# Four attention layers and a mixture of experts on one core: plain transposes, a host-turned context, a new place for subtracting the maxima, and routing in quarters

## The chip, the cores and the metric

One core of a Trainium2 chip runs the whole program in one launch. TensorE (PE) multiplies and transposes, VectorE (DVE) and ScalarE (ACT) read its results from PSUM, GpSimd (POOL) does elementwise work and issues the indirect DMAs, and SyncE (SP) issues the other DMAs. The metric is device time in microseconds, lower is better.

## The reference

The state is x, 64 batch items of 128 tokens by 128 features. Eight layers are added to it in turn. The first eight layers alternate cross-attention over a 120-row context and a feed-forward block; the last block holds a causal attention across the batch and a mixture of experts. Cut to what the change touches:

```python
for layer in (0, 1, 2, 3):                  # cross-attention, 16 heads of 8
    q, k, v = heads(layernorm(x) @ Wq.T + bq), heads(ctx @ Wk.T + bk), heads(ctx @ Wv.T + bv)
    p = softmax(q @ k.T * scale + bias_or_mask)       # layer 3: p = exp / (sum + 1e-6)
    x = x + merge(p @ v) @ Wo.T + bo                  # layer 3 has no Wo
    x = x + ffn[layer](layernorm(x))                  # Hadamard, convolution, 8 experts, ...
# last block, on h = layernorm(x):
h = h + causal_attention(ln1(h))                      # attention 4, 128 keys
u = ln2(h)
top_p, top_i = top_k(softmax(u @ router), 2)          # 8 experts, top 2
slot = expert * cap + position_in_expert              # position = running count over tokens
exp_in[slot] = u                                      # "dealing"
moe[token] += top_p * expert_ffn(exp_in)
x = x + h + moe
```

The position in an expert's list is a running count over all 8192 tokens (in the kernel, over 64 columns of 128 tokens).

## The kernel before

The five attentions (0 to 4) are one function per engine, run 64 times, once per batch item; SBUF tiles have two buffers, and the semaphores' counts set the order. There is no planner: every engine's order is the order in which its `body(I, has)` is written. Four bodies make one turn of a hardware loop. In body I, PE works on several items at once:

- `scores_by_key` of item I (lines 548 and 555): keys by queries into four PSUM banks, with mask or bias. In its middle stands `turn_max` (line 531), which transposes the row maxima of item I; ACT copies them to `mT` (line 913).
- `turn_out` of item I-2 (line 596): the divided outputs are transposed. It waits for `o_ready` from DVE.
- `less_max` of item I (line 565): subtracts the maxima in PSUM. ACT's two `exps` (line 928) wait for it.
- `scores_by_query` of item I+1, half 0 (lines 520 and 525): queries by keys, from which DVE takes the maxima. It waits for `k_ready`, which DVE's `keys` (line 1270) gives.
- `project_out` (601), `project_v` (500), `turn` (482 for the state, 484 for the context), `values` (579), then `scores_by_query` half 1 (520, 525), `project` (494, 495) and `by_row` (589), which brings the value sums and the denominators back to one row per token with a 128 by 72 selection matrix.

DVE's body is: `divide` of item I-2 (1321, 1323), `keys` of item I+1 (1270), two `maxima` (1289) after half 0, `add_out` (1340), `values_in` (1280), statistics (1196), two `maxima` after half 1, `max_parts` (1307, 1309). SP's body loads the context (line 318) and the mask two items ahead once the item's context has been transposed (`T_ready`), in attention 0 it also sends the bias out (348) and loads it back four times replicated (358).

The last stage (`moe`) adds the attention's output in groups of four columns, takes statistics of all 64 columns, normalises (ACT 1092, DVE 1596 and 1598), transposes and multiplies by the router (PE 871, 874), then routes all 64 columns at once on DVE (1607 to 1649): two picks, a running count in six doubling steps, slots. Only then does POOL start the dealing, 128 indirect DMAs (line 1806), one for each column and choice. The experts (PE 834 to 852) start when all are dealt. POOL's `add_hidden` (1790) adds h to x beside DVE's additions.

## Time and profile before

| what | us |
|---|---|
| median of 3 runs | 3541.54 |
| lowest and highest | 3540.31, 3547.58 |
| profiled execution, its own time | 3540.87 |
| span in the profile | 3539.0 |
| PE busy | 2904.4 (82%) |
| DVE busy | 2114.8 (60%) |
| ACT busy | 1634.9 (46%) |
| POOL busy | 763.6 (22%) |
| chain that ended last | PE 74%, DVE 9%, issue 6%, POOL 4% |

The profile is of one execution; the 1.9 us between its own time and its span lie before the first and after the last instruction. Busy time is the time in which an engine had an instruction in flight. Shares of the whole span mix stages with different limits: the attentions and feed-forward blocks fill the first 2900 us, the last 640 us belong to the mixture of experts, and in 167 us of these (3020 to 3187) PE, ACT and DVE do nothing. The mean granted TensorE clock is 0.905 of full speed.

### The profile page before, as it was taken

The numbers are of one execution on the slowest core, as the hardware profiler recorded it, in microseconds if no ns is written. First come the engines' busy times: TensorE is split into PE (matmuls) and PEld (weight loads), VectorE is DVE, ScalarE is ACT, GpSimd is POOL, SyncE is SP. The second block draws the span as 40 slices with busy tenths as digits, with TensorE's granted clock in tenths as the row PEclk, the third lists the DMA queues.
The fourth block names the chain that finished last, engine by engine and source line by source line (L and its number), as shares of the span: only waits on it lengthen the run. The fifth ranks groups of instructions, "written<-read, shape, count | busy, mean of one in ns | idle before, by whom it ended". The sixth has DMA issues, their size and how long they took to land.

```text
span 3539.0 us, 125769 instructions
## 1 busy us (share of the span) xinstructions
PE 2904.4 (82%) x47718; PEld 2003.9 (57%) x47719; DVE 2114.8 (60%) x6147; ACT 1634.9 (46%) x3518; POOL 763.6 (22%) x1063
## 2 busy tenths in 40 slices
PE   2999986799998998999988699991999974009994
PEld 2777765577773445777744466661666654006773
DVE  5666659677766775777743577776677756102223
ACT  4555554465553334565643355556555544002331
POOL 1333310233330000000001222220000003674553
PEclk9999995799999998999989799995999995559997
DMA  7332323212240000000000111121000020112214
GB/s 204 75 77 72 76 63 111 51 45 48 47 132 1 0 0 14 9 10 9 10 1 0 23 18 19 18 65 56 19 20 20 20 60 6 45 34 77 69 45 154
DMA packets 245521, 161.47 MB, mean 46 GB/s; under 512 B 102868, under 2 KB 219386, under 8 KB 244358
## 3 DMA queue, kind: packets, MB, share of 16 engines
q1 hardware_dynamic: 236166, 145.71, 15.5%
q0 software_dynamic: 9216, 13.88, 1.2%
q8 instruction: 91, 1.49, 0.2%
q14 instruction: 48, 0.39, 0.0%
HBM read 107.93 MB, written 56.82 MB: 47 GB/s over the span
## 4 chain that ended last, share of the span: by engine, by line
PE 74%; DVE 9%; issue 6%; POOL 4%; ACT 2%; SPq 2%; DMA 1%; ACTq 0%; DVEq 0%; POOLq 0%
PE ps L579 9%; PE ps L555 9%; PE ps L520 6%; PE ps L525 6%; PE ps L722 5%; PE ps L842 4%; PE ps L852 4%; PE ps L548 4%; POOL slots L1806 3%; PE ps L494 3%; PE ps L589 3%; PE ps L601 3%; PE ps L565 3%; PE ps L500 2%; PE ps L596 2%
## 5 line engine op out<-in xcount | busy, mean ns | idle before, releaser
L1289 DVE TENSOR_REDUCE negmax<-ps 128x4 f32<-128x480 f32 (+1 forms) x1280 | 790.1, 659 | 465.8 <-PE ps L525 450.8
L928 ACT ACTIVATE ex<-ps 120x1024 f32<-120x1024 f32 (+1 forms) x640 | 620.3, 1021 | 70.5 <-PE ps L565 43.3
L555 PE MATMUL ps<-qk 32*120 32x128 f32 (+1 forms) x10240 | 448.2, 291 | 0.0
L1750 POOL TENSOR_SCALAR ffb<-ffb 128x480 bf16<-128x480 int32 (+1 forms) x128 | 232.4, 1816 | 678.2 <-PE ps L565 557.6
L555 PEld LDWEIGHTS ps<-qk 32*120 32x120 f32 (+1 forms) x10240 | 339.1, 183 | 21.7
L579 PE MATMUL ps<-ex,vpad 120*32 120x128 f32 (+1 forms) x10240 | 348.3, 277 | 0.9 <-DVE qk L1323 0.9
L579 PEld LDWEIGHTS ps<-ex,vpad 120*32 120x32 f32 (+1 forms) x10240 | 261.6, 110 | 53.0 <-issue 48.3
L1108 ACT ACTIVATE ex<-ps 128x512 f32<-128x512 f32 x160 | 95.6, 597 | 385.0 <-PE ps L842 385.0
L913 ACT COPY mT<-ps 128x128 bf16<-128x128 bf16 x320 | 85.2, 266 | 373.4 <-PE ps L531 373.4
L1270 DVE SCALAR_TENSOR_TENSOR qk<-ps,cols,cpack 128x480 f32<-128x480 f32 (+1 forms) x320 | 228.7, 715 | 43.5 <-ACT qk L907 43.5
L525 PE MATMUL ps<-qk 32*128 32x480 bf16 (+1 forms) x1280 | 250.3, 388 | 0.0
L1758 POOL TENSOR_TENSOR x<-x,rows 128x128 f32 (+1 forms) x192 | 87.3, 455 | 711.2 <-ACT xn L938 397.7
L907 ACT ACTIVATE qk<-ps,qbias 128x128 f32<-128x128 f32 x320 | 117.7, 368 | 195.2 <-PE ps L495 195.2
L520 PE MATMUL ps<-ffb,identb 32*32 32x480 bf16 x3072 | 153.8, 375 | 54.2 <-DVE qk L1270 37.6
L589 PE MATMUL ps<-cpack,qk 128*128 128x72 f32 x1280 | 185.0, 267 | 7.0 <-ACT qk L923 7.0
L1816 POOL DMA_INDIRECT z<-h_all,z_row x160 | 155.5, 972 | 157.3 <-DVE pick_c L1662 107.7
L923 ACT COPY qk<-ps 128x256 f32<-128x256 f32 x320 | 119.2, 373 | 148.2 <-PE ps L579 147.8
L722 PE MATMUL ps<-h_all,xqT 128*128 128x512 f32 x384 | 184.6, 617 | 0.0
L482 PE MATMUL ps<-cpack,xn 128*128 128x128 f32 x320 | 89.4, 279 | 112.2 <-DMA xn<-u_dram 68.6
L834 PE MATMUL ps<-cpack,h_all 128*128 128x128 f32 x160 | 24.7, 280 | 186.7 <-DMA h_all<-slots 186.7
L589 PEld LDWEIGHTS ps<-cpack,qk 128*128 128x128 f32 x1280 | 169.9, 193 | 11.3 <-ACT qk L923 11.3
L494 PE MATMUL ps<-xcT,wm 128*128 128x128 f32 x640 | 158.9, 331 | 2.5 <-ACT xcT L902 2.2
(226 smaller groups left out, 5205.6 us busy)
## 6 DMA issues: line engine op xcount, KB each, us to landing
ffb<-b_dram SPq DMA_DIRECT2D x256, 90.0 KB, 2.2
ctx_sb<-in_ctx SPq DMA_DIRECT2D x256, 60.0 KB, 1.8
ffb<-in_mask SPq DMA_DIRECT2D x256, 60.0 KB, 1.9
slots<-xw SPq DMA_DIRECT2D x1, 10560.0 KB, 30.9
h_all<-slots SPq DMA_DIRECT2D x40, 264.0 KB
z<-xw SPq DMA_DIRECT2D x1, 8192.0 KB, 24.8
b_dram<-bparts SPq DMA_DIRECT2D x64, 90.0 KB, 1.8
w_sb<-in_L_W SPq DMA_DIRECT2D x2, 2048.0 KB, 10.0
```

The lines of the kernel that those rows point to most:

```text
L494: pe.matmul(front[:, 0:P], wm[:, 0, :], xcT[:, j, 0:P], start=True, stop=True)
L520: pe.matmul(a_ps[c][32 * m:32 * m + 32, 0:HG * nk], identb[of, of], bc(bias4(j)[of, m, :], HG), start=True, stop=False, skip_group_check=True)
L525: pe.matmul(a_ps[c][:, 0:HG * nk], high(qs[of, j, :]), high(kblk[of, j, 0:HG * nk]), start=False, stop=True, skip_group_check=True).then_i ...
L555: pe.matmul(bank(g)[:, k * P:(k + 1) * P], kblk[of, j, k * nk:(k + 1) * nk], qs[of, j, :], start=False, stop=False, skip_group_check=True)
L579: mm = pe.matmul(pv_ps[of, b * P:(b + 1) * P], vpad[0:nk, j, 2 * k + b, of], ex[0:nk, j, h * P:(h + 1) * P], start=b == 0 and k == 0, stop ...
L589: mm = pe.matmul(tr_ps[:, b * 72:b * 72 + 72], pv_sb[:, j, b * P:(b + 1) * P], pick9, start=True, stop=True)
L722: mm = pe.matmul(ps[:, j, :], xqT[:, j, tap:tap + P], wconv[:, tap, :], start=False, stop=tap == 2)
L928: act.activation(ex[0:nk, j, c * 1024:(c + 1) * 1024], b_ps[c][0:nk, :], ACT.Exp).then_inc(S["e_ready"], 1)
L1270: dve.scalar_tensor_tensor(kblk[:, j, 0:HG * nk].rearrange("p (a n) -> p a n", a=HG), bc(front[:, P:P + nk], HG), cols[:, 2 * s + 1:2 * s ...
L1289: dve.tensor_reduce(negmax[:, j, HG * g:HG * g + HG], a_ps[g % 2][:, 0:HG * nk].rearrange("p (a n) -> p a n", a=HG), AX.X, ALU.max, negate ...
L1750: pool.tensor_scalar(mask4[:, j, :, :].rearrange("p c n -> p (c n)"), raw[:, j, :, :].rearrange("p c n -> p (c n)"), 0.0, MASKED, ALU.is_e ...
L1816: pool.indirect_dma_start(z, bass.IndirectOffsetOnAxis(z_row[:, b, j:j + 1], 0), y_out[:, b, j, :], None, bounds_check=NZ - 1, oob_is_err= ...
```

## The change

1. `by_row` uses two plain transposes (128 by 128) in place of two products with the 128 by 72 selection matrix; the results lie 16 columns apart, and DVE reads them so.
2. The host hands the context over transposed. In attentions 0 to 3 PE no longer transposes it, ACT copies 128 columns in place of 248, and the context's loads wait for both projections (`vproj_ready`, `proj_ready`) of the item whose buffer they overwrite.
3. In PE's body `turn_max` leaves the middle of `scores_by_key` and stands right behind `turn_out`; `scores_by_query` half 0 of the next item now precedes `less_max`. The wait for `o_ready` stands ahead of both transposes, in attention 3 too. On ACT the copy of the transposed state moves between the two exponentials.
4. The last stage runs four times over 16 columns: addition, statistics, normalisation, logits, routing (a running total is carried from quarter to quarter, and the running count takes four doubling steps). POOL deals a quarter's 32 indirect DMAs as soon as it is routed. Adding h to x goes from POOL to DVE, behind the routing.

```diff
...
@@ -180,9 +181,9 @@
-        mT_ps = ps[:, 0, 0:64].bitcast(BF16)
+        mT_ps = ps[:, 7, P:P + 64].bitcast(BF16)
-        pv_ps, oT_ps, tr_ps = back[:, 0:2 * P], back[:, 0:P], back[:, 2 * P:2 * P + NH * (DH + 1)]
+        pv_ps, oT_ps, tr_ps = back[:, 0:2 * P], back[:, 0:P], back[:, 2 * P:4 * P]
...
@@ -369,7 +372,12 @@
                 def reload(I):
 
                     i = num(I)
-                    sp.wait_ge(S["T_ready"], nth("T_ready", s, i))
+                    if s == 4:
+                        sp.wait_ge(S["T_ready"], nth("T_ready", s, i))
+                    else:
+                        sp.wait_ge(S["vproj_ready"], nth("vproj_ready", s, i))
+                        sp.sem_inc(S["sp_step"], 1)
+                        sp.wait_ge(S["proj_ready"], nth("proj_ready", s, i))
                     sp.sem_inc(S["sp_step"], 1)
                     if s in (1, 3):
                         sp.wait_ge(S["bias_ready"], nth("bias_ready", s, i))
...
@@ -476,22 +484,20 @@
-                        pe.wait_ge(S[f"ctx_in{j}"], nth_dma("ctx_in0", s, t))
-                    mm = pe.transpose(front[:, 0:P], xn[:, j, :], ident)
-                    if s < 4:
-                        mm = pe.transpose(front[:, P:P + NC], ctx_sb[:, j, :], ident[0:NC, 0:NC])
-                    mm.then_inc(S["T_ready"], 1)
+                    pe.transpose(front[:, 0:P], xn[:, j, :], ident).then_inc(S["T_ready"], 1)
                 def kv_src(j):
-                    return xcT[:, j, 0:P] if s == 4 else xcT[:, j, P:P + NC]
+                    return xcT[:, j, :] if s == 4 else ctxT[:, j, :]
                 def project(I):
+                    if s < 4:
+                        pe.wait_ge(S[f"ctx_in{j}"], nth_dma("ctx_in0", s, t))
...
@@ -548,8 +554,6 @@
                     for k in range(HG):
-                        if k == 2:
-                            turn_max(I)
                         for g in range(NG):
@@ -586,13 +590,11 @@
                     for b in range(2):
-                        mm = pe.matmul(tr_ps[:, b * 72:b * 72 + 72], pv_sb[:, j, b * P:(b + 1) * P], pick9,
-                                       start=True, stop=True)
+                        mm = pe.transpose(tr_ps[:, b * P:(b + 1) * P], pv_sb[:, j, b * P:(b + 1) * P], ident)
                 def turn_out(I):
-                    pe.wait_ge(S["o_ready"], nth("o_ready", s, num(I)))
                 def project_out(I):
...
@@ -604,12 +606,16 @@
                     now, done, last, nxt, far = I, item(I, -2), item(I, -1), item(I, 1), item(I, 2)
                     if has(0):
                         scores_by_key(now, not has(-1))
-                    if has(-2) and s != 3:
-                        turn_out(done)
+                    if has(-2):
+                        pe.wait_ge(S["o_ready"], nth("o_ready", s, num(done)))
+                        if s != 3:
+                            turn_out(done)
+                    if has(0):
+                        turn_max(now)
+                    if has(1):
+                        scores_by_query(nxt, False, 0)
                     if has(0):
                         less_max(now)
-                    if has(1):
-                        scores_by_query(nxt, False, 0)
                     if has(-2) and s != 3:
                         project_out(done)
                     if has(0):
@@ -619,10 +625,8 @@
                     if has(2):
                         turn(far)
                     if has(-1):
-                        if has(-2):
-                            pe.wait_ge(S["o_ready"], nth("o_ready", s, num(done)))
-                            if s != 3:
-                                pe.wait_ge(S["oT_ready"], nth("oT_ready", s, num(done)))
+                        if has(-2) and s != 3:
+                            pe.wait_ge(S["oT_ready"], nth("oT_ready", s, num(done)))
                         values(last)
                     if has(1):
                         scores_by_query(nxt, False, 1)
...
@@ -818,13 +824,15 @@
                     turn_back(t)
 
             def moe():
-                turn_all_moe()
-
-                pe.wait_ge(S["route_dve"], 1)
-                pe.matmul(ps[:, 6, :], trib[:], selbf, start=True, stop=True)
-                pe.matmul(ps[:, 7, :], onesb[:], selbf, start=True, stop=True).then_inc(S["route_pe"], 1)
+                for c in range(NQ):
+                    logits(c)
+                    of = ps[:, 4 + c % 2, :]
+                    pe.wait_ge(S["route_dve"], c + 1)
+                    pe.matmul(of[:, P:2 * P], trib[:], selbf[:, 0:P], start=True, stop=True)
...
@@ -898,8 +909,7 @@
-                    w = P if s == 4 else P + NC
-                    act.copy(xcT[:, j, 0:w], front[:, 0:w]).then_inc(S["xcT_ready"], 1)
+                    act.copy(xcT[:, j, :], front[:, 0:P]).then_inc(S["xcT_ready"], 1)
@@ -947,9 +957,10 @@
                     if has(0):
                         exps(I, 0)
-                        exps(I, 1)
                     if has(2):
+                    if has(0):
+                        exps(I, 1)
                     if has(-1):
                     if has(3):
...
@@ -1576,77 +1591,98 @@
             def moe():
+                for c in range(NQ):
+                    part = slice(c * QB, (c + 1) * QB)
+                    for t in range(c * QB // 4, (c + 1) * QB // 4):
+                    chain[0] += QB
...
+                    link(dve.tensor_tensor(a1, ve, vo, ALU.add))
+                    link(dve.tensor_tensor(a2, me, mo, ALU.subtract))
...
+                    for t in range(c * QB // 4, (c + 1) * QB // 4):
...
+                    pick(lg, m1, q0)
+                    link(dve.scalar_tensor_tensor(q1, q0, MASKED, lg, ALU.mult, ALU.add))
+                    pick(q1, m2, q2)
+                    link(dve.tensor_tensor(sel, q0, q2, ALU.add))
+                    dve.tensor_tensor(m2, m2, m1, ALU.subtract).then_inc(S["route_dve"], 1)
+                    dve.wait_ge(S["route_dve"], c + 1)
+                    dve.sem_inc(S["route_act"], 1)
...
+                    link(dve.tensor_copy(q1, total))
+                    while k < QB:
+                        link(dve.tensor_tensor(new[:, k:, :], old[:, k:, :], old[:, :QB - k, :], ALU.add))
+                        link(dve.tensor_copy(new[:, 0:k, :], old[:, 0:k, :]))
...
+                    link(dve.tensor_tensor(new, new, bc(run_before, QB), ALU.add))
+                    link(dve.tensor_tensor(run_before, run_before, old[:, QB - 1, :], ALU.add))
...
+                    for n, chosen in enumerate((q0, q2)):
+                        link(dve.tensor_copy(slot_of[:, n, part], top))
+                    dve.wait_ge(S["route_act"], 2 * c + 2)
...
+                    dve.sem_inc(S["routed"], 1)
+
+                for t in range(NB // 4):
+                    dve.tensor_tensor(at4(x, t), at4(x, t), at4(h_all, t), ALU.add).then_inc(S["x_added"], 4)
...
@@ -1781,14 +1818,6 @@
                             settled()
                             pool.tensor_copy(work[:, j, 0:P], at(h_all, 4 * t + j)).then_inc(S["f_cp"], 1)
 
-            def add_hidden():
-
-                with pool.Fori(0, NB // 4) as t:
-                    pool.wait_ge(S["y_added"], t + 1)
-                    for j in range(4):
-                        i = 4 * t + j
-                        pool.tensor_tensor(at(x, i), at(x, i), at(h_all, i), ALU.add).then_inc(S["x_added"], 1)
-
             def blanks():
 
                 pool.wait_ge(S["stage_go"], GO[10])
@@ -1800,8 +1829,9 @@
             def deal():
 
                 pool.wait_ge(S["cleared"], 32)
-                pool.wait_ge(S["routed"], 1)
                 for i in range(NB):
+                    if i % QB == 0:
+                        pool.wait_ge(S["routed"], i // QB + 1)
                     for c in range(2):
                         pool.indirect_dma_start(slots, bass.IndirectOffsetOnAxis(slot_of[:, c, i:i + 1], 0), xw[:, i, :],
                                                 None, bounds_check=NE * CAP - 1, oob_is_err=False
```

The order on PE in one turn of attention 0, from one `by_row` to the next half of the queries' scores, before. The names are the tiles written and read: `mparts` the maxima, `qk` with `cpack` an output or value sums to be turned, `ffb` the bias, `mT` the turned maxima.

```order
L589 MATMUL ps<-cpack,qk 128x72 x2
L548 MATMUL ps<-identb,ffb 120x4x32 x48
L555 MATMUL ps<-qk 120x128 x8
L530 ISA
L531 MATMUL ps<-identb,mparts 128x128
L555 MATMUL ps<-qk 120x128 x8
L596 MATMUL ps<-cpack,qk 128x128
L565 MATMUL ps<-mT,selb 120x128 x16
L513 REGISTER_ALU
L515 REGISTER_ALU
L520 MATMUL ps<-ffb,identb 32x480 x8
L525 MATMUL ps<-qk 128x480 x2
```

And the same place of the changed kernel:

```order
L593 MATMUL ps<-cpack,qk 128x128 x2
L554 MATMUL ps<-identb,ffb 120x4x32 x48
L559 MATMUL ps<-qk 120x128 x16
L598 MATMUL ps<-cpack,qk 128x128
L536 ISA
L537 MATMUL ps<-identb,mparts 128x128
L521 REGISTER_ALU
L526 MATMUL ps<-ffb,identb 32x480 x8
L531 MATMUL ps<-qk 128x480 x2
L569 MATMUL ps<-mT,selb 120x128 x16
L603 MATMUL ps<-wm,oT 128x128
```

The sixteen products with `mT` (line 565, now 569) have moved from ahead of the queries' scores to behind them, and so to between half 0 and half 1; the key products are no longer split.

POOL in the last stage, before:

```order
L1806 DMA slots<-xw,slot_of 20480x132 [waits routed,cleared]
L1806 DMA slots<-xw,slot_of 20480x132 x127
L1816 DMA z<-h_all,z_row 16384x128 [waits m_y,m_pick]
```

And after, where one block of 128 has become four of 32, each with a wait of its own:

```order
L1836 DMA slots<-xw,slot_of 20480x132 [waits routed,cleared]
L1836 DMA slots<-xw,slot_of 20480x132 x31
L1836 DMA slots<-xw,slot_of 20480x132 [waits routed]
L1836 DMA slots<-xw,slot_of 20480x132 x31
L1836 DMA slots<-xw,slot_of 20480x132 [waits routed]
L1836 DMA slots<-xw,slot_of 20480x132 x31
```

## Rows read from the trace of the kernel before

**Rows 1.** timeline of PE, attention 1: start us, us, engine line op, operands, count [idle before]

```profile
707.70 0.44 PE L565 MATMUL ps<-mT,selb 32*120 32x128 bf16 x16
708.07 0.40 PE L520 MATMUL ps<-ffb,identb 32*32 32x480 bf16 x8
...
709.25 0.27 PE L482 MATMUL ps<-cpack,xn 128*128 128x128 f32 x1
709.36 0.27 PE L484 MATMUL ps<-cpack,ctx_sb 120*128 120x120 f32 x1
709.56 1.08 PE L579 MATMUL ps<-ex,vpad 120*32 120x128 f32 x32
710.57 0.39 PE L520 MATMUL ps<-ffb,identb 32*32 32x480 bf16 x8
...
711.75 0.57 PE L589 MATMUL ps<-cpack,qk 128*128 128x72 f32 x4
712.25 0.44 PE L548 MATMUL ps<-identb,ffb 32*120 32x128 bf16 x16
```

**Rows 2.** timeline of DVE, the same stretch of attention 1

```profile
704.84 1.22 DVE L1289 TENSOR_REDUCE negmax<-ps 128x4 f32<-128x480 f32 x2
...
706.89 0.71 DVE L1270 SCALAR_TENSOR_TENSOR qk<-ps,cols,cpack 128x480 f32<-128x480 f32 x1
708.82 1.22 DVE L1289 TENSOR_REDUCE negmax<-ps 128x4 f32<-128x480 f32 x2 [1.22 <-PE ps L525]
```

**Rows 3.** timeline of PE, attention 3

```profile
2108.55 0.40 PE L520 MATMUL ps<-ffb,identb 32*32 32x480 bf16 x8 [0.53 <-DVE qk L1270]
```

**Rows 4.** timeline of DVE, attention 3

```profile
2107.39 0.71 DVE L1270 SCALAR_TENSOR_TENSOR qk<-ps,cols,cpack 128x480 f32<-128x480 f32 x1
```

**Rows 5.** timeline of PE, attention 4

```profile
2886.49 0.40 PE L565 MATMUL ps<-mT,selb 32*128 32x128 bf16 x16
2886.83 0.41 PE L520 MATMUL ps<-causal,identb 32*32 32x512 bf16 x8
```

**Rows 6.** timeline of DVE, attention 4

```profile
2885.76 0.74 DVE L1270 SCALAR_TENSOR_TENSOR qk<-ps,cols,cpack 128x512 f32<-128x512 f32 x1
```

**Rows 7.** line 531 (one per batch item) in 400 us of attention 0

```profile
100.00:500.00 400.00, 13.10 (x57) 5.47 (x57) 1.00 0.30 74
```

**Rows 8.** timeline of SP's DMA queue, attention 0

```profile
303.27 1.75 SPq L358 DMA_DIRECT2D ffb<-b_dram  x4
305.74 0.36 SPq L318 DMA_DIRECT2D ctx_sb<-in_ctx  x1
306.43 0.38 SPq L348 DMA_DIRECT2D b_dram<-bparts  x1
```

**Rows 9.** line 358, the bias loads of attention 0: issue to landing

```profile
DMA to landing us min/median/max: 1.9/2.2/3.3
```

**Rows 10.** timeline of DVE, last stage up to the routing

```profile
2912.17 0.69 DVE L1582 TENSOR_TENSOR h_all<-h_all,xw  x1 [9.77 <-DMA xw<-y_dram]
...
2945.42 0.51 DVE L1173 TENSOR_TENSOR t<-stats 128x64 f32<-128x64 f32 x1
...
2950.45 0.69 DVE L1596 TENSOR_TENSOR ex<-ex,rows 128x512 f32<-128x512 f32 x1 [1.81 <-ACT ex L1092]
...
2988.39 0.69 DVE L1596 TENSOR_TENSOR ex<-ex,rows 128x512 f32<-128x512 f32 x1 [1.10 <-ACT ex L1092]
...
2993.39 0.69 DVE L1607 TENSOR_REDUCE t<-ps 128x64 f32<-128x512 f32 x1 [3.14 <-PE ps L874]
```

**Rows 11.** line 1806, the dealing: duration ns min/median/max, first and last start us

```profile
L1806 POOL DMA_INDIRECT slots<-xw,slot_of x128: 971/972/1186, 3019.9 to 3185.0; - x128
```

**Rows 12.** groups by line, DVE: busy us, mean ns of one | idle before

```profile
L1323 DVE TENSOR_TENSOR qk<-ps,rec 128x128 f32<-128x128 f32 x320 | 93.2, 291 | 11.0
...
L1309 DVE TENSOR_TENSOR mparts<-negmax,mparts 128x16 bf16<-128x16 f32 x256 | 44.6, 174 | 8.8
```

**Rows 13.** line 1790, POOL's additions beside DVE's: duration ns min/median/max

```profile
L1790 POOL TENSOR_TENSOR x<-x,h_all x64: 447/449/932, 2913.1 to 2945.8; - x64
```

195 lines of the change are left out of this document (100 added, 95 removed).

## The prediction

> **What bounds the kernel now.** I first split the span by stages: up to 2900 us the five attentions, each 64 items of about 6.5 to 7 us, hold most of the time; from 2912 us the last stage runs alone. Then I read the timelines of PE and DVE side by side for one item of an attention, because an average busy share (PE 82%) does not say which wait ends last.
>
> In attention 1 PE has no gap, so it looks like the bound. Yet the item closes a second ring, over DVE, that is as long. Call Q0 the start of the half 0 of the queries' scores (708.07) and Q1 that of half 1 (710.57) [rows 1]. The ring is: Q0 to Q1 2.50 us; Q1 to the start of DVE's two maxima 0.75 (708.82 less 708.07, the same two steps at half 0); maxima to the start of `keys` 2.05 (706.89 less 704.84); `keys` to the next Q0 1.18 (708.07 less 706.89) [rows 1, 2]. Sum 6.48. In attention 3 PE stands idle 0.53 us before Q0 and waits for `keys`, with 1.16 from the start of `keys` to Q0 [rows 3, 4]: there the ring is the bound already. In attention 4 the last step is 1.07 (2886.83 less 2885.76) [rows 5, 6]. So a step of 1.07 to 1.16 is what the handover costs at least, and attention 1 has only about 0.1 us of slack. Anything put between Q0 and Q1 lengthens the ring, and anything taken from PE outside it is worth that slack at most.
>
> In the last stage the reader is to see a chain: DVE adds and takes statistics from 2912.17, normalises from 2950.45, routes from 2993.39 [rows 10]; POOL's dealing starts at 3019.9 and its last of 128 DMAs at 3185.0 [rows 11]. Nothing else runs in those 165 us.
>
> **The attentions, part by part.** The moved subtraction (line 565) takes 0.34 to 0.37 us up to the next instruction (2886.49 to 2886.83; 707.70 to 708.07) [rows 1, 5]. It stood between `keys` and Q0, hidden under the wait; now it stands between Q0 and Q1. I take 0.34. The context's transpose leaves that same stretch: 709.25 to 709.36, 0.11 us [rows 1]. New Q0 to Q1 in attentions 1 and 2: 2.50 + 0.34 - 0.11 = 2.73. The ring: 2.73 + 0.75 + 2.05 + 1.07 = 6.60, against 6.48: +0.12, so +8 us over 64 items, in each of the two. Attention 3 has the whole +0.23, less 0.05 as its handover can shrink from 1.16 towards 1.07: +0.18, or +12 us. Attention 4 never had a context transpose and has no slack: +0.34, or +22 us.
>
> The plain transposes in `by_row` lie outside Q0 to Q1. Before, they take 0.50 us (711.75 to 712.25); a pair of transposes takes 0.31 (709.25 to 709.56) [rows 1]. These 0.19 us, and whatever the unsplit key products save, come from PE's time and turn into waiting for `o_ready` and `k_ready`: I count them at nothing in attentions 1 to 4. If the ring were not there they would count in full (a rival below). The new wait for `o_ready` ahead of both transposes has queued behind it Q0 itself; but `divide` ends before `keys` does on DVE, so `k_ready` comes last. What is turned and copied in between (0.11 + 0.27 us of transposes, 0.27 of ACT's copy) must be there by Q0 + 0.64; I count that at nothing, and price it as a rival. The copy of the turned state between the exponentials keeps `add_out` on DVE ahead of `values_in`; had it stayed behind both, the later exponentials would have held up DVE.
>
> Attention 0 has more key products, 57 items in 400 us, 7.0 each [rows 7]. The ring allows 6.6. But SP's queue is now late: the context load waits for `project_v`, which ends about Q0 + 1.7 (the start of `turn` is Q0 + 1.18 [rows 1], now 0.34 later, and a product still drains), and the bias out and back stand behind it. From the rows: 0.3 to the context load, 0.7 to the bias out, 0.7 to the first load back (305.74 to 306.43 is such a step), 1.4 to the last of four (1.75 less one) [rows 8], 1.9 to 2.2 to land [rows 9], 0.2 to wake PE: 1.7 + 0.3 + 0.7 + 0.7 + 1.4 + 2.05 = 6.85, to 7.1 with the wake and the slower landing. Before, the load back waited for the subtraction alone (303.27 is its start) and was never late. I take 6.87 against 7.0: -8 us; the ends are -25 (6.6) and +6 (7.1).
>
> Attentions together: -8 + 8 + 8 + 12 + 22 = +42 us. Ends: -5 (attention 0 at the ring, and 0.05 less per item elsewhere) and +70 (subtraction at 0.37, handover at 1.16, attention 0 at 7.1). The start of a stage, where PE now turns the state before the context has landed, I leave in the range: a few us of gain at most.
>
> **The last stage.** One quarter on DVE: additions and statistics (2945.42 - 2912.17) / 4 = 8.3. From there to the first normalised group 5.0 for 64 columns [rows 10]; with 16 columns the eight small instructions shrink, 4.2. Three further groups at (2988.39 - 2950.45) / 15 = 2.53: 7.6. From the last group to the first pick 5.0 [rows 10]. Routing: some 30 instructions of 128 columns or near at 0.29 plus 0.03 between, 9.6, and 15 small ones at 0.17 plus 0.03, 3.0 [rows 12], and 0.5 of waiting for PE's counts: 13.1. Sum 38.2. Routing all at once took 26.5 (to 3019.9) [rows 10, 11], so the four cost 26 us more DVE time, but only the first lies on the path. Dealing starts at 2912.2 + 38.2 = 2950.4 in place of 3019.9: 69.5 earlier. A quarter's dealing takes 165.1 / 4 = 41.3 us, over 38.2, so POOL does not wait again. DVE's additions of h (16 at about 0.7) end well before the dealing does. I take off 3.5 us for POOL being slowed by DVE: -66 us, ends -70 and -45.
>
> Here the trace has a warning: beside DVE's additions one of POOL's took between 447 and 932 ns [rows 13], 33.2 us for 64 or 1.16 times the least. No row shows dealing beside DVE. The Trainium skill (SBUF — State Buffer, Who interferes with whom) says that a DVE instruction with two SBUF inputs contends with a GpSimd instruction that reads SBUF, by an exclusive lock. By that rule each such DVE instruction could stop the dealing for its whole length.
>
> **Sum.** 3540.87 + 42 - 66 = 3517; the profiled execution is 0.7 us under the median, so 3517.5, forecast 3517, or 0.7% faster.
>
> **Rivals.**
> (a) PE's time counts in full, since PE is the busiest engine. Then 256 x 0.11 + 320 x 0.19 = 89 us come off with no loss from the move: 3541 - 89 - 66 = 3386. For it: no gaps in attention 1. Against it: the gap before Q0 in attention 3 and the ring's sum. The Trainium skill (Perfetto Trace Analysis, Identifying the Most-Contended Engine) says to optimise the busiest engine first; the idle time before Q0 in attention 3 speaks against reading it so here. 5%.
> (b) Slower, by the dealing: DVE's two-input instructions stop POOL. Per quarter 4 + 8 of 0.69 and some 20 of 0.29, 14 us, in three quarters, and 11 us of additions of h: 53 us if each blocks for its length. 3517 + 53 = 3570. It decides the sign from 24 us, that is when nearly half of that time blocks. For it rows 13, against it that an indirect DMA holds POOL for 972 ns mostly in its own code. 8%.
> (c) The turned maxima reach `less_max` late, since transposes and ACT's copy now follow `o_ready`: PE waits 0.2 us or more between Q0 and Q1, at 320 items 64 us: 3581. I find about 0.2 us to spare. 5%.
> (d) The quarters bring nothing, since DVE takes over 41.3 us for each and the dealing waits three times. At 45 us: the first starts 7 later and three gaps of 4 add up: -66 + 7 + 11 = -48, still 3535. It is inside the range.
>
> **How the numbers follow.** My forecast, with its ends, has 82%. Low: -5 and -70 would be 3466, but both ends at once are unlikely; I put 3485. High: +70 and -45 would be 3566; the likeliest case's own range ends at 3545, and to take in part of (b) and (c) I go to 3552. What the measurement can tell from no change is 0.2%, 7 us. Faster by more: four fifths of the 82% and more, and (a): 0.80. Within: 0.07. Slower: 0.13, (b), (c) and the upper end.
>
> **What would show it.** Right: in attentions 1 to 4 Q0 to Q1 about 0.23 longer (0.34 in attention 4), a wait of PE for `keys` before Q0 in every item, periods of 6.60, 6.60, 6.62 and 6.77 in the plain items; in attention 0 the scores' wait for the bias loads; dealing from about 2950 plus what the attentions added, with gaps under 0.4 us between the quarters. Wrong: periods near 6.1 with PE full (a), a dealing longer than 175 us (b), a wait of line 565's successor for ACT's copy (c). The forecast fails if the attentions lose more than 66 us or gain.

## The result and the profile after

| | before | changed |
|---|---|---|
| median, us | 3540.23 | 3524.41 |
| lowest and highest of 8 runs | 3539.12, 3547.58 | 3519.9, 3533.71 |
| profiled execution | 3540.87 | 3525.29 |
| span in the profile | 3539.0 | 3523.3 |

The ratio is 0.9954, with an interval of 0.9943 to 0.9964: the change makes the kernel faster by 0.45%, 15.8 us. That is small, but clear of the noise. The forecast was 3517 with a range of 3485 to 3552.

To see where the time went, both traces were cut at ACT's copies of the turned maxima, of which each attention has 64, one per item. From the first to the last copy are 63 intervals:

| us | att. 0 | att. 1 | att. 2 | att. 3 | att. 4 | last copy to end of span |
|---|---|---|---|---|---|---|
| before | 438.5 | 411.5 | 413.4 | 410.2 | 410.9 | 647.1 |
| changed | 470.5 | 408.3 | 411.1 | 422.0 | 425.6 | 583.1 |
| difference | +32.0 | -3.2 | -2.3 | +11.8 | +14.7 | -64.0 |
| forecast | -8 | +8 | +8 | +12 | +22 | -66 |

The attentions lose 53.0 us between these copies (forecast +42), the last stage gains 64.0. The rest of the difference of the spans, 15.7 us less, lies in the stages between, which end 4.7 us sooner.

A total over 63 intervals mixes three things: the items in the middle, the first and last few, and items in which TensorE's granted clock fell to half (last section). The items in the middle, without the stretches of low clock, take on average (the median for each of the four places in a turn of the hardware loop, then their mean; in brackets the plain item, the median of all):

| us | att. 0 | att. 1 | att. 2 | att. 3 | att. 4 |
|---|---|---|---|---|---|
| before | 6.99 | 6.51 (6.47) | 6.55 (6.47) | 6.54 (6.43) | 6.53 (6.46) |
| changed | 7.24 | 6.51 (6.44) | 6.58 (6.48) | 6.66 (6.55) | 6.74 (6.64) |
| forecast, plain item | 6.87 | (6.60) | (6.60) | (6.62) | (6.77) |

The stretches of low clock come on top: about 16 us in attention 0, 6.6 in attention 3 and 3.4 in attention 4, together some 26 of the 53.0.

PE works less and is idle more. From the page of the changed kernel, busy us, share and instructions of each engine (before: PE 82%):

```profile
PE 2743.3 (78%) x46829; PEld 1889.7 (54%) x46829; DVE 2155.4 (61%) x6318; ACT 1559.4 (44%) x3530; POOL 738.0 (21%) x999
```

The waits of PE in the changed kernel: line waited at and what for, us in total, times, longest.

```profile
PE ps L526 <- DVE qk L1285: 115.6, 191, 1.4
PE ps L842 <- DMA h_all<-slots: 82.0, 1, 82.0
...
PE ps L526 <- DMA ffb<-b_dram: 60.4, 52, 6.4
```

Line 526 is the first product of `scores_by_query` (520 before), 1285 is `keys` (1270), 842 the first product of an expert. PE now waits 82 us for the dealt slots, 187 before. The two waits at line 526 are where the attentions stand still: one for `keys`, one for the bias loads, most of it (54.0 us) in attention 0.

The timeline of PE over one item of attention 1 in the changed kernel (start, us, instruction, idle before it), which answers to [rows 1]; line 569 is the subtraction of the maxima, 593 `by_row`, 598 `turn_out`, 603 `project_out`:

```profile
713.75 0.33 PE L598 MATMUL ps<-cpack,qk 128*128 128x128 f32 x1 [0.41 <-DVE qk L1338]
...
714.62 0.40 PE L526 MATMUL ps<-ffb,identb 32*32 32x480 bf16 x8 [0.49 <-DVE qk L1285]
714.95 0.39 PE L531 MATMUL ps<-qk 32*128 32x480 bf16 x2
714.96 0.60 PE L569 MATMUL ps<-mT,selb 32*120 32x128 bf16 x16
715.49 0.49 PE L603 MATMUL ps<-wm,oT 128*128 128x128 f32 x2
...
716.03 0.27 PE L489 MATMUL ps<-cpack,xn 128*128 128x128 f32 x1
716.23 1.08 PE L583 MATMUL ps<-ex,vpad 120*32 120x128 f32 x32
717.24 0.40 PE L526 MATMUL ps<-ffb,identb 32*32 32x480 bf16 x8
...
718.43 0.38 PE L593 MATMUL ps<-cpack,qk 128*128 128x128 f32 x2
718.74 0.44 PE L554 MATMUL ps<-identb,ffb 32*120 32x128 bf16 x16
```

and DVE beside it, answering to [rows 2]:

```profile
713.61 0.71 DVE L1285 SCALAR_TENSOR_TENSOR qk<-ps,cols,cpack 128x480 f32<-128x480 f32 x1
715.37 1.22 DVE L1304 TENSOR_REDUCE negmax<-ps 128x4 f32<-128x480 f32 x2 [1.05 <-PE ps L531]
```

The reader is to see three things. PE has a gap where it had none: 0.41 before `turn_out` and 0.49 before Q0. Q0 to Q1 is 717.24 less 714.62 = 2.62, against 2.50 before: longer by 0.12, not by 0.23. And `keys` to Q0 is 1.01, shorter than the 1.07 that the prediction took for the least. By_row's pair takes 0.31 (718.43 to 718.74) in place of 0.50, as worked out.

Attention 3, timeline of PE (answers to [rows 3]) and of DVE ([rows 4]):

```profile
2037.21 0.40 PE L526 MATMUL ps<-ffb,identb 32*32 32x480 bf16 x8 [0.71 <-DVE qk L1285]
2037.55 0.60 PE L569 MATMUL ps<-mT,selb 32*120 32x128 bf16 x16
2039.61 0.40 PE L526 MATMUL ps<-ffb,identb 32*32 32x480 bf16 x8
```

```profile
2036.06 0.71 DVE L1285 SCALAR_TENSOR_TENSOR qk<-ps,cols,cpack 128x480 f32<-128x480 f32 x1
```

Attention 4, the same two views ([rows 5, 6]):

```profile
2608.93 0.41 PE L526 MATMUL ps<-causal,identb 32*32 32x512 bf16 x8 [0.57 <-DVE qk L1285]
...
2611.58 0.41 PE L526 MATMUL ps<-causal,identb 32*32 32x512 bf16 x8
```

```profile
2607.84 0.74 DVE L1285 SCALAR_TENSOR_TENSOR qk<-ps,cols,cpack 128x512 f32<-128x512 f32 x1
```

PE waits for `keys` before Q0 in 57, 59 and 55 items of attentions 2, 3 and 4. In attention 1 it stands before Q0 in 61, and for 47 of these the profile names no engine. In attentions 3 and 4 `keys` to Q0 is 1.15 and 1.09, Q0 to Q1 2.40 and 2.65, where before it is 2.27 and 2.43.

Attention 0 is the surprise. SP's DMA queue there (answers to [rows 8]), the landing times of the bias loads ([rows 9]), and PE:

```profile
305.11 0.35 SPq L321 DMA_DIRECT2D ctxT<-in_ctxT  x1
305.78 0.37 SPq L351 DMA_DIRECT2D b_dram<-bparts  x1
306.35 1.75 SPq L361 DMA_DIRECT2D ffb<-b_dram  x4
```

```profile
DMA to landing us min/median/max: 2.1/2.4/4.0
```

```profile
303.17 0.39 PE L526 MATMUL ps<-ffb,identb 32*32 32x480 bf16 x8 [0.98 <-DMA ffb<-b_dram]
304.36 0.38 PE L506 MATMUL ps<-wm,ctxT 128*120 128x128 f32 x2
...
310.64 0.40 PE L526 MATMUL ps<-ffb,identb 32*32 32x480 bf16 x8 [1.23 <-DMA ffb<-b_dram]
```

Line 506 is `project_v`, 321 the context load, 351 and 361 the bias out and back. One turn of this loop is 310.64 less 303.17 = 7.47 us: Q0 to the context load 1.94, to the bias out 0.67, to the first load back 0.57, and from there to the next Q0 4.29. This turn is one of the longer ones: over the middle items the medians are 1.94, 0.67, 0.63 and 3.99, and 7.25 for the turn.

The last stage, DVE (answers to [rows 10]); line 1602 adds y, 1627 normalises, 1640 picks:

```profile
2961.05 0.69 DVE L1602 TENSOR_TENSOR h_all<-h_all,xw 128x512 f32<-128x512 f32 x1 [9.30 <-DMA xw<-y_dram]
...
2967.19 0.18 DVE L1612 TENSOR_TENSOR t<-stats 128x16 f32<-128x16 f32 x1
...
2970.97 0.69 DVE L1627 TENSOR_TENSOR ex<-ex,rows 128x512 f32<-128x512 f32 x1 [1.71 <-ACT ex L1101]
...
2978.04 0.69 DVE L1627 TENSOR_TENSOR ex<-ex,rows 128x512 f32<-128x512 f32 x1 [1.05 <-ACT ex L1101]
...
2983.03 0.29 DVE L1640 TENSOR_REDUCE t<-ps 128x16 f32<-128x128 f32 x1 [3.50 <-PE ps L885]
...
2995.72 0.69 DVE L1602 TENSOR_TENSOR h_all<-h_all,xw 128x512 f32<-128x512 f32 x1 [0.15 <-DVE xw L1681]
```

and the dealing, duration in ns (min/median/max), first and last start (answers to [rows 11]):

```profile
L1836 POOL DMA_INDIRECT slots<-xw,slot_of x128: 971/972/1503, 2996.6 to 3169.1; - x128
```

A quarter takes 2995.72 less 2961.05 = 34.7 us on DVE, not 38.2. The dealing begins right behind the first, at 2996.6, and runs without a wait for DVE: its gaps are 0.3 us, but for one of 3.0 that the kernel before has too. But it takes 172.5 us in place of 165.1.

### The profile page after: what moved, and what is told of

Its sections match the earlier page's. It is cut to its first block, busy times and chain, and to the rows that moved or that the text cites. A ratio compares the mean times of both kernels' runs of the same rounds, so it can differ in the third digit from the quotient of the medians.

```text
span 3523.3 us, 123502 instructions
## 1 busy us (share of the span) xinstructions
PE 2743.3 (78%) x46829; PEld 1889.7 (54%) x46829; DVE 2155.4 (61%) x6318; ACT 1559.4 (44%) x3530; POOL 738.0 (21%) x999
## 3 DMA queue, kind: packets, MB, share of 16 engines
q8 instruction: 89, 1.46, 0.2%
## 4 chain that ended last, share of the span: by engine, by line
PE 50%; DVE 19%; issue 13%; SPq 5%; DMA 5%; POOL 4%; ACT 2%; DVEq 1%; ACTq 0%; POOLq 0%
PE ps L583 8%; PE ps L526 6%; DVE negmax L1304 6%; PE ps L728 5%; PE ps L531 5%; PE ps L850 4%; PE ps L860 4%; DVE qk L1285 4%; DMA ffb<-b_dram 4%; POOL slots L1836 3%; PE ps L569 3%; PE ps L603 3%; PE ps L506 2%; SPq L361 2%; DVE rec L1336 2%
## 5 line engine op out<-in xcount | busy, mean ns | idle before, releaser
L938 ACT ACTIVATE ex<-ps 120x1024 f32<-120x1024 f32 (+1 forms) x640 | 659.9, 1033 | 371.5 <-PE ps L569 371.5
L559 PE MATMUL ps<-qk 32*120 32x128 f32 (+1 forms) x10240 | 362.2, 280 | 0.0
L583 PE MATMUL ps<-ex,vpad 120*32 120x128 f32 (+1 forms) x10240 | 358.7, 282 | 2.4 <-issue 1.5
L559 PEld LDWEIGHTS ps<-qk 32*120 32x120 f32 (+1 forms) x10240 | 316.7, 186 | 0.0
L583 PEld LDWEIGHTS ps<-ex,vpad 120*32 120x32 f32 (+1 forms) x10240 | 269.1, 112 | 57.8 <-issue 54.2
L1836 POOL DMA_INDIRECT slots<-xw,slot_of x128 | 132.0, 1031 | 619.8 <-DVEq L1682 578.4
L569 PE MATMUL ps<-mT,selb 32*120 32x128 bf16 (+1 forms) x5120 | 191.4, 225 | 1.8 <-ACT mT L923 1.8
L489 PE MATMUL ps<-cpack,xn 128*128 128x128 f32 x320 | 90.1, 282 | 111.0 <-DMA xn<-u_dram 68.4
L526 PEld LDWEIGHTS ps<-ffb,identb 32*32 32x32 bf16 x3072 | 48.1, 88 | 215.5 <-issue 215.0
L1713 DVE TENSOR_TENSOR h_all<-ps,pick_c 128x512 f32<-128x512 f32 x40 | 27.7, 691 | 218.7 <-PE ps L860 218.7
```

Of the source, the lines that this page charges most:

```text
L526: pe.matmul(a_ps[c][32 * m:32 * m + 32, 0:HG * nk], identb[of, of], bc(bias4(j)[of, m, :], HG), start=True, stop=False, skip_group_check=True)
L559: pe.matmul(bank(g)[:, k * P:(k + 1) * P], kblk[of, j, k * nk:(k + 1) * nk], qs[of, j, :], start=False, stop=False, skip_group_check=True)
L569: mm = pe.matmul(bank(g)[:, k * P:(k + 1) * P], selb[of, k, 0:nk], mT[of, j, :], start=False, stop=True, skip_group_check=True)
L583: mm = pe.matmul(pv_ps[of, b * P:(b + 1) * P], vpad[0:nk, j, 2 * k + b, of], ex[0:nk, j, h * P:(h + 1) * P], start=b == 0 and k == 0, stop ...
L938: act.activation(ex[0:nk, j, c * 1024:(c + 1) * 1024], b_ps[c][0:nk, :], ACT.Exp).then_inc(S["e_ready"], 1)
L1836: pool.indirect_dma_start(slots, bass.IndirectOffsetOnAxis(slot_of[:, c, i:i + 1], 0), xw[:, i, :], None, bounds_check=NE * CAP - 1, oob_i ...
```

## The experiments

My theory had three parts: the move of the subtraction lengthens the ring over DVE; attention 0 loses by SP's queue; the last stage's gain is its own and stands apart. The expectations speak of 62 intervals where there are 63; their figures are those of the tables here. Each row below is a kernel's profile cut as above.

| us | median | ratio to before, interval | att. 0 | att. 1 | att. 2 | att. 3 | att. 4 | dealing |
|---|---|---|---|---|---|---|---|---|
| before | 3540.2 | | 438.5 | 411.5 | 413.4 | 410.2 | 410.9 | 165.1 |
| changed | 3524.4 | 0.9954 (0.9943 to 0.9964) | 470.5 | 408.3 | 411.1 | 422.0 | 425.6 | 172.5 |
| e4 quarters alone | 3474.6 | 0.9814 (0.9798 to 0.983) | 438.5 | 411.5 | 413.2 | 410.7 | 410.9 | 172.4 |
| f1 plain turns alone | 3521.1 | 0.9943 (0.9926 to 0.9959) | 426.8 | 410.3 | 408.9 | 411.4 | 410.3 | 165.0 |
| f2 context alone | 3513.8 | 0.9926 (0.9908 to 0.9944) | 431.9 | 403.4 | 406.8 | 404.2 | 411.1 | |
| e1 bias first | 3472.6 | 0.9804 (0.9787 to 0.982) | 415.2 | 409.2 | 415.8 | 424.1 | 423.5 | 172.4 |
| e2 move undone | 3459.9 | 0.9776 (0.9754 to 0.9799) | 451.3 | 401.0 | 402.1 | 407.6 | 410.4 | |
| e3 both | 3429.3 | 0.9691 (0.9675 to 0.9708) | 420.4 | 399.2 | 402.0 | 407.8 | 410.2 | 172.4 |
| g1 move in attention 0 | 3420.1 | 0.966 (0.9647 to 0.9674) | 414.7 | 400.4 | 400.9 | 412.4 | 410.0 | 172.4 |

**e1, the bias ahead of the context in SP's queue.**

```diff
                 def body(I, has):
-                    if has(3):
-                        reload(item(I, 1))
                     if s == 0:
                         if has(3):
                             bias_out(item(I, 3))
                         if has(2):
                             bias_back(item(I, 2), True)
+                    if has(3):
+                        reload(item(I, 1))
```

> The changed kernel, but in attention 0 SP sends the bias out and fetches it back before it waits for project_v and loads the next context. Theory A (attention 0 lost 32 us because the bias stands in SP's queue behind the context load): PE's wait for the bias loads ahead of the queries' scores (0.98 to 1.23 us per item, 60 us in all) goes, attention 0's 62 intervals shrink from 470 us to 418 to 440 us, the time from 3524 to about 3487 (3475 to 3500). Rival B (the loss comes from the longer ring over DVE and the stretches of low clock that it brings, and the wait for the DMA only takes the place of another): attention 0 stays within 10 us of 470, the time above 3510.

Measured 3472.6, 51.8 us less than the changed kernel, of which attention 0 gives 55.3 (470.5 to 415.2). Theory A, and by more than the 30 to 52 us that it expected of the attention; the time lies just under its range of 3475 to 3500 too. Not all of the 55.3 us is the wait itself: the seven stretches of low clock in attention 0, about 16 us, are gone as well. The queue and PE in e1, the same stretch:

```profile
304.16 1.76 SPq L361 DMA_DIRECT2D ffb<-b_dram  x4
306.31 0.35 SPq L321 DMA_DIRECT2D ctxT<-in_ctxT  x1
306.98 0.37 SPq L351 DMA_DIRECT2D b_dram<-bparts  x1
```

```profile
303.04 0.40 PE L526 MATMUL ps<-ffb,identb 32*32 32x480 bf16 x8 [0.38 <-issue]
...
309.47 0.40 PE L526 MATMUL ps<-ffb,identb 32*32 32x480 bf16 x8 [0.19 <-issue]
```

The loads back now leave 1.12 us after Q0 (304.16 less 303.04), not 3.18 (306.35 less 303.17), and Q0 waits for no DMA. The item shown takes 6.43, the middle items 6.65 on average. Two lines moved in SP's program were worth more than three times what the whole change had brought.

**e2, the move undone.** On PE the order of before stands again, with the other three parts kept; ACT's copy of the turned state is behind both exponentials again.

```diff
+                        if k == 2:
+                            turn_max(I)
...
                     if has(-2) and s != 3:
                         turn_out(done)
                     if has(0):
-                        turn_max(now)
-                    if has(1):
-                        scores_by_query(nxt, False, 0)
-                    if has(0):
                         less_max(now)
+                    if has(1):
+                        scores_by_query(nxt, False, 0)
```

> The changed kernel with the move alone undone: on PE the maxima turned among the key products, the subtraction before the queries' scores again, ACT's copy of the turned state after both exponentials; context turned on the host, plain transposes and quarters stay. Theory A (the move lengthens the ring over DVE by the subtraction): the ring is that of before less the context's 0.11 us between the halves: attentions 1 to 3 at about 404 us per 62 intervals (after: 408, 411, 422), attention 4 at 411 (after 426), attention 0 a little shorter than 470 since the subtraction releases the bias's buffers earlier: 3524 less 45 = 3479 (3465 to 3495). Rival B (the move pays for itself, since without it PE stands still for ACT's copies of the turned maxima and outputs): 3524 or more.

Measured 3459.9, 64.5 us less than the changed kernel. The attentions give 19.2, 7.3, 9.0, 14.4 and 15.2, together 65.1: the move costs all of it, and with SP's queue as it is it pays in no attention (g1 below has the exception). The time went beyond theory A's lower end of 3465. Rows of PE and of DVE in attention 1 of e2 (line 571 is the subtraction):

```profile
716.30 0.44 PE L571 MATMUL ps<-mT,selb 32*120 32x128 bf16 x16
716.67 0.40 PE L526 MATMUL ps<-ffb,identb 32*32 32x480 bf16 x8
719.07 0.40 PE L526 MATMUL ps<-ffb,identb 32*32 32x480 bf16 x8
```

```profile
715.60 0.71 DVE L1285 SCALAR_TENSOR_TENSOR qk<-ps,cols,cpack 128x480 f32<-128x480 f32 x1
```

Q0 to Q1 is 2.40, against 2.62 with the subtraction in between: the subtraction costs 0.22 there, although ahead of Q0 it takes 0.37 up to the next instruction. `keys` to Q0 is 1.07 in place of 1.01. So the move's price on the ring is 0.22 - 0.06 = 0.16 us in a plain item of attention 1, or 10 us in 63 intervals. Measured with SP's order mended in both (e1 less e3) are 10.0 in attention 1, 13.8 in 2, 16.3 in 3 and 13.3 in 4; in 3 and 4 the handover does not shrink, and some 6 of their us together are stretches of low clock, of which e1 has more.

**e3, both edits.**

> Both edits: the move undone, and in attention 0 the bias ahead of the context in SP's queue. Theory A of both: 3479 less some 40 us = 3440 (3425 to 3465), attention 0 at about 425 us. Rival B (both edits take away the same waiting): no better than the better of the two alone.

Measured 3429.3, near the forecast of 3440. The edits don't take away the same waiting in attentions 1 to 4. In attention 0 they do so in part: 470.5 becomes 415.2 by e1, 451.3 by e2, 420.4 by both.

**e4, the quarters alone,** on the kernel before (the last stage's part of the diff, unchanged).

> The kernel before with the last stage in quarters alone. Theory A (the last stage gains 64 us by itself, and what the attentions lose is owed to the other parts): 3540 less 64 = 3476 (3470 to 3482), dealing at about 1031 ns each as in the changed kernel. Rival B (the last stage's gain depends on the attentions' change, or the quarters cost something in the attentions too): over 3490.

Measured 3474.6, that is 65.7 us less than before on the same chip (3540.3), and the attentions are those of before to within 0.5 us. The forecast had -66. The part stands alone.

**f1, plain transposes alone,** on the kernel before: the part of the diff on `by_row`, `tr_ps`, `divide` and `pick9`.

> The kernel before with plain transposes in by_row alone. Theory A (they save PE 0.19 us per item, which counts only where the ring over DVE is not the bound, that is in attention 0): attention 0 438.5 less 12 = 426 us, the others within 2 us of 411, 413, 410, 411; 3540 less 12 = 3528. Rival B (PE's time counts everywhere): each attention 12 us shorter, 3480.

Attention 0 gained 11.7 us, the forecast of theory A; attentions 1, 3 and 4 changed by -1.2, +1.2 and -0.6. Attention 2 gained 4.5, outside the 2 us of theory A. The time fell by 19.7 us in place of 12 (interval 14 to 26). The traces say where the difference lies. In attentions 1 and 2 the plain item shrank from 6.47 to 6.37 us, in attentions 3 and 4 by at most 0.03. Two items of f1's attention 1, PE and DVE:

```profile
704.31 0.40 PE L519 MATMUL ps<-ffb,identb 32*32 32x480 bf16 x8
...
710.68 0.39 PE L519 MATMUL ps<-ffb,identb 32*32 32x480 bf16 x8
```

```profile
709.61 0.71 DVE L1268 SCALAR_TENSOR_TENSOR qk<-ps,cols,cpack 128x480 f32<-128x480 f32 x1
```

The item takes 710.68 less 704.31 = 6.37, and `keys` to Q0 is 1.07, where it was 1.18 before. PE's saving of 0.19 counted until the handover had reached its least, that is by 0.10: just the slack that the prediction had given attention 1. In attention 1's total it is hidden by the last two intervals, 7.8 and 9.7 us in place of 6.5 and 6.3; the granted clock fell there for 3.4 us. So theory A holds for attentions 0, 3 and 4. In 1 and 2 PE was the bound before, with the ring 0.10 us behind it.

**f2, the host-turned context alone,** with SP's order of e1.

> The kernel before with the context turned on the host alone, and in attention 0 the bias ahead of the context load in SP's queue. Theory A (0.11 us leave the stretch between the halves and so the ring): attentions 1 and 2 some 7 us shorter (404, 406), attention 3 shorter by 0 to 7, attention 4 as before, attention 0 some 7 us shorter: 3540 less 25 = 3515. Rival B (the copy of the context that ACT no longer makes gives more than PE's transpose; ACT's copy of the turned state shrinks and project starts sooner): over 40 us, under 3500.

Attentions 0 to 3 gained 6.6, 8.1, 6.6 and 6.0 us, about 63 x 0.11 = 6.9 each, and attention 4, which has no context, nothing. Measured 3513.8, 26.9 us less (expected 25). That is theory A's size. Attention 3 shows its mechanism: Q0 to Q1 is 2.17 in place of 2.27, with the handover at 1.15 in both. In attentions 1 and 2 the handover stays at 1.17, so there the 0.11 us came off PE's own chain.

The three parts by themselves give -65.7 - 19.7 - 26.9 = -112.3; e3, which holds all three, gives -111.0. They add up, to within intervals of several us each: none hides another by much.

**f4, more two-input work on DVE beside the dealing.**

```diff
+                for t in range(64):
+                    link(dve.tensor_tensor(nrm4[:, t % 2, :, :], at4(xT_all, t % 16), at4(xT_all, (t + 1) % 16), ALU.add))
```

> Both edits of e3 (3429 us), and behind DVE's 16 additions of h 64 more instructions of the same size (128x512 f32, two inputs in SBUF, into scratch) beside the dealing. Theory A (DVE's instructions with two SBUF inputs slow the dealing's instructions from 1.0 to 1.5 us): some 45 us of them, a third of which the dealing loses: dealing 15 us longer than in e3, 3444. Rival B (the dealing is slowed by something else that happens beside it, such as its own DMA traffic): dealing as in e3.

**f5, the same with one input.**

```diff
+                for t in range(64):
+                    link(dve.tensor_scalar(nrm4[:, t % 2, :, :], at4(xT_all, t % 16), 1.0, None, ALU.add))
```

> The same with 64 additions of a constant, with one input in SBUF (128x512 f32). Theory A (it is the second input that matters): dealing as in e3, within 2 us, 3429. Rival B (any work of DVE in SBUF slows the dealing): as much longer as in f4.

**f3, without the additions of h.**

```diff
-                for t in range(NB // 4):
-                    dve.tensor_tensor(at4(x, t), at4(x, t), at4(h_all, t), ALU.add).then_inc(S["x_added"], 4)
```

> Both edits of e3, with DVE's 16 additions of h to x left out of the computation. Theory A (of the 7.4 us by which the dealing grew from 165.1 to 172.5, the part beside these additions is 0.52 us on each of about 6 instructions): dealing 172.4 less 3 = 169.4 us, 3426. Rival B (the routing's small two-input instructions cost nothing, it was all the additions): dealing at 165.1, 3422. Rival C (not the additions): dealing 172.4.

The dealing took 177.7 us in f4, 173.3 in f5, 169.8 in f3, and 172.4 in e3. Of the times f3's is 3426.3 (expected 3426); those of f4 and f5, 3431.0 and 3433.0 from two runs each, can't be told from e3's 3429.3, so the dealing itself is the measure. It is slowed by two-input instructions, but in f4 by 5.3 us, a third of the 15 expected; theory A holds in kind and not in size. One row each, the changed kernel beside its 16 additions, then f4, then f5:

```profile
3104.21 1.50 POOL L1836 DMA_INDIRECT slots<-xw,slot_of  x1 [0.30 <-issue]
```

```profile
3011.29 1.15 POOL L1839 DMA_INDIRECT slots<-xw,slot_of  x1 [0.30 <-issue]
```

```profile
3023.20 1.04 POOL L1839 DMA_INDIRECT slots<-xw,slot_of  x1 [0.30 <-issue]
```

The 16 additions of the changed kernel start 0.60 us apart, at 0.677 us each, so that one is always in flight; those of f4 are linked by a semaphore and start 0.72 us apart at 0.69 each. Packed they hold a dealing instruction up by 0.53 us, linked by 0.18; with one input every other instruction is held up by 0.07.

The sizes follow from the rows. In the changed kernel 27 dealing instructions are held up, and each of them ends 0.84 to 0.85 us after the end of the two-input addition that was in flight when it began; in f4 it is the same for 57, within 0.84 to 0.86. One such pair of the changed kernel, POOL and DVE beside a normalised group:

```profile
3010.31 1.42 POOL L1836 DMA_INDIRECT slots<-xw,slot_of  x1 [0.30 <-issue]
```

```profile
3010.19 0.69 DVE L1627 TENSOR_TENSOR ex<-ex,rows 128x512 f32<-128x512 f32 x1 [1.51 <-ACT ex L1101]
```

The addition ends at 3010.88, the dealing instruction at 3011.73. So a dealing instruction waits once, near its start, for the instruction in flight; an addition that starts 0.27 us or more later does not lengthen it. Dealing instructions therefore start 1.81 us apart beside packed additions, three of their steps, and 1.45 beside linked ones, two steps, in place of 1.28. The price is set by how much of DVE's instruction is left when one of POOL's begins, not by DVE's busy time.

By the same rows the 7.4 us are 2.6 beside the additions of h (f3 gives the same), 3.2 beside the normalisation, 1.4 beside the additions of y, and 0.1 beside the routing, where the longest of 30 dealing instructions takes 1.01 us. The routing's two-input instructions are 0.35 us at most; nine of them began 0.03 to 0.04 us ahead of a dealing instruction, and it was not held up. Rival B of f3 was right in that the routing costs nothing, and wrong in that the rest was all the additions of h.

**g1, the best version.** e3's attention 0 was 5 us slower than e1's, the one place where the move seemed to help. g1 is e3 with the move kept for `s == 0`:

```diff
+                    if has(0) and s == 0:
+                        turn_max(now)
-                    if has(0):
+                    if has(0) and s:
                         less_max(now)
                     if has(1):
                         scores_by_query(nxt, False, 0)
+                    if has(0) and s == 0:
+                        less_max(now)
```

> Both edits of e3 (3429 us), but the move kept in attention 0 alone, where the 62 intervals took 415.2 us with it (e1) and 420.4 us without (e3). Theory A (in attention 0 PE's time is the bound and the ring has room, so that the later subtraction costs nothing and PE no longer stands still for ACT's copies): attention 0 at 415, the other attentions as in e3, 3424. Rival B (attention 0's difference was chance): 3429 to 3431, attention 0 at 420.

Measured 3420.1, with attention 0 at 414.7: theory A's times, 0.3% under e3 by the medians. Its reason is not shown as it stands. In e3's attention 0 the waits list no stop of PE for ACT's copies, and PE is busy 179.2 of 180 us. In g1's PE is busy 169.4 of the same 180 and stands before Q0 in most items, with `keys` to Q0 at 1.15 in place of 1.46: PE's work got shorter by more than the item did, and the ring became the bound. It beats the kernel before by 3.4% (3.26 to 3.53) and the changed one by 3.0%. The two intervals to before (0.9647 to 0.9674, 0.9675 to 0.9708) only just part, so that g1 is better than e3 rests as much on attention 0's 5.7 us as on the time.

## Why the prediction was right, and where not

The result lies 7 us above the forecast and well inside the range. Taken by its steps:

- **What bounds the kernel: right.** After the change the ring over DVE is the bound of attentions 1 to 4; before, it was that of 3 and 4, and in 1 and 2 it stood 0.10 us behind PE, as the prediction had it. PE became 161 us less busy (2904.4 to 2743.3) and the attentions got longer. Rival (a), 3386, is refuted; f1 shows it by itself, where PE's saving of 0.19 us counts in attention 0 in full, in 1 and 2 by the 0.10 of slack, and in 3 and 4 not.
- **The subtraction between Q0 and Q1: right in place, mis-sized.** Taken 0.34 us, measured 0.22 in attentions 1 and 2 and 0.22 in attention 4 (2.65 against 2.43). Its time of 0.34 to 0.37 had been read from rows where it stands ahead of Q0 [rows 1, 5]. Behind Q0 its first product starts 0.01 us after those of line 531 (714.95, 714.96), beside them; why it costs less there was not tried. The handover in attentions 1 and 2 shrank as well, to 1.01 and 1.06. So the plain items of attentions 1 and 2 are 0.03 shorter and 0.01 longer where 0.12 longer was forecast, and shorter first and last items bring the totals to -3.2 and -2.3 against +8 each. Attention 4 came out at +14.7 where +22 was. Attention 3 at +11.8 fits the +12 by luck: its middle items account for 7, the first and last for -2, and stretches of low clock, in no term of the sum, for 6.6.
- **Attention 0: the step that failed.** The mechanism was named, that the load back stands behind `project_v` and the context load; its size was wrong. The sum allowed 2.0 us from Q0 to the context load (measured 1.94), 1.4 to the first load back (1.24), and from there 1.4 for the other issues and 2.05 for landing, 3.45, or 3.65 with the wake. Measured are 4.29 in the turn shown and 3.99 in the median. No run shows the 0.2 of the wake by itself; the rows give issues, landing and wake together. The landing was taken from [rows 9], 1.9 to 2.2, whose maximum of 3.3 was passed over; now it is 2.1 to 4.0, with a median of 2.4, and PE needs the last of the four. The four loads leave right behind the context load and the bias out; that these delay them is likely and was not tried. The turn came to 7.25 in place of 6.87; against before its middle items are 14 us longer together. Another 16 of the +32.0 are the seven stretches of low clock, which the sum did not have at all and which went with the waits in e1. The floor was right: 6.6 was taken for the ring, and e1 has 6.65 and brings attention 0 23 us under before. Forecast -8, measured +32.0, outside the step's own ends of -25 and +6.
- **What was counted at nothing.** `divide` before `keys`, and the turned maxima in time for the subtraction: the waits show no line of size for ACT's copy of the maxima (1.8 us in all before line 569). Rival (c) did not come. The stages between, not in the sum, end 4.7 us sooner. The low clock, 26 us in all, was in no term.
- **The ends of the attentions' sum: not what their terms give.** For the low end the terms are 17 us for attention 0 and 4 x 64 x 0.05 = 13 for the others, off 42: +12, not -5. For the high end they come to about +84, not +70. The measured 53.0 lies inside either.
- **The last stage: right, by two errors that nearly cancel.** Quarter 34.7 in place of 38.2: additions and statistics 6.1 (8.3 had been read from a loop, which is written out now), routing 12.7 (13.1), the first normalised group after 3.8 (4.2), the others 7.1 (7.6), the pick after 5.0 (5.0). That is 3.5 us less per quarter. The dealing starts 35.5 us after DVE's first addition, where it was 107.7: 72.2 sooner, forecast 69.5. It is slowed by 7.4 in place of 3.5. -64.0 against -66.
- **Rival (b), the dealing stopped by DVE: right in kind, a seventh of its size.** It priced 53 us and decided the sign from 24; 7.4 came. The rule of the Trainium skill (SBUF — State Buffer, Who interferes with whom), an exclusive lock while a DVE instruction has two SBUF inputs, was cited with it. The trace agrees with the rule at one point of a dealing instruction: near its start it waits for the end of the two-input addition in flight, in 27 of 27 held up. It does not agree for the whole length, since an addition that starts 0.27 us or more into one runs in its usual 0.67 to 0.69 and holds nothing up. The price had taken the routing's 20 short instructions a quarter in full, and they cost 0.1 us.

So the right total came from a right account of the last stage, and from attentions where 40 us too little in one place met about 30 us too much in the others. The second is luck, and so is that 26 us of low clock, which nothing in the sum stood for, filled the gap.

## What to carry to other kernels

When two engines are close, write down the ring through both, with start-to-start times, and ask of each moved instruction on which arc of the ring it lands: an instruction that hides under a wait costs time once it is moved behind the wait (0.22 us an item here), whatever it does for the busiest engine. When a wait is added to one DMA in an in-order queue, everything behind it inherits the wait; price the last of several DMAs behind it with more than the median landing time (3.99 us came here where 3.65 was summed), and put the transfers with the least slack first. Parts of a change are best run one by one: here three of four parts were worth 112 us together, and the fourth, with a queue order that came with them, gave back 96 of them.

## What the runs showed of the hardware

The kernels that leave PE idle more in the attentions show more stretches in which its granted clock fell from 1.00 to 0.50, that is from 2.4 to 1.2 GHz, in the midst of an attention. The kernel before has none in the midst of one (two of 3.4 us within 5 us of the start of attentions 3 and 4); the changed kernel has seven in attention 0, four in attention 3 and two in attention 4, of 3.4 to 6.8 us each. In the windows of the changed kernel below, the columns are us, busy us of PE, PEld, DVE, ACT and POOL, granted clock, DMA share, GB/s: first 70 us at the usual clock, then one such stretch.

```profile
2050.00:2120.00 70.00, 57.84 (x1332) 41.35 (x1331) 49.51 (x136) 36.02 (x74) 19.72 (x11) 1.00 0.11 18
2125.60:2132.40 6.80, 6.80 (x97) 5.02 (x96) 4.07 (x12) 2.82 (x6) 1.62 (x1) 0.50 0.11 18
```

PE was busy 83% of the 70 us before this stretch (57.84 of 70.00), idle 0.7 us ahead of each Q0. Over this stretch `keys` comes 7.80 us after `keys` (2123.02 to 2130.81) and then 7.16 us, where 6.55 is usual: such a stretch costs 1.9 us. One of 3.4 us costs 1.5 (8.06 in place of 6.55, at 2151.5). So the four, 20.4 us together, are 6.6 us of attention 3's +11.8. In attention 0 each costs 1.5 to 3.5 us, the seven about 16. They are chance in part: g1's attention 3, the same code as e3's, had five such stretches, 27 us together, where e3's had three, 17 us (one of each near the start), and took 412.4 us against 407.8; by the prices above that is all of these 4.6 us. f1, which only takes 0.19 us an item from PE, has one of 6.8 us in attention 3. In attention 0 e1, e3 and g1 have none, where PE no longer waits for the bias loads. Which idling brings one, the runs don't show.

The disturbance between the dealing and DVE goes both ways. The 64 instructions of f4 and of f5 on DVE, duration in ns (min/median/max):

```profile
L1688 DVE TENSOR_TENSOR ex<-xw x64: 675/691/693, 3007.3 to 3053.0; 128x512 f32<-128x512 f32 x64
```

```profile
L1688 DVE TENSOR_SCALAR ex<-xw x64: 409/427/696, 3018.0 to 3050.8; 128x512 f32<-128x512 f32 x64
```

Of these 64 with two inputs none was held up, and POOL was; those with one input took up to 696 ns in place of 427 (486 on average), and POOL was hardly slower. Besides the inputs the two differ in length, 0.43 against 0.69 us, which no run takes apart.
